# Layer 2's dynamic convolution: eight of a tile's nine products made two at a time

**Trace summary.** How to read it: one execution, slowest core, us unless ns; L and a number is a source line. 1 busy time by engine, 2 the same in 40 slices (tenths; PEclk the granted TensorE clock), 3 DMA queues, 4 the chain that set the end, 5 groups by cost and what they waited for, 6 DMA issues and landing times. The chain is left out here.

```text
span 1070.4 us, 12960 instructions; the slowest of 8 cores (1059.3 to 1070.4 us)
## 1 busy us (share of the span) xinstructions
PE 900.4 (84%) x4698; PEld 689.6 (64%) x4698; DVE 727.3 (68%) x1043; ACT 357.6 (33%) x542; POOL 370.7 (35%) x258
## 2 busy tenths in 40 slices
PE   0567898999676999999999994886599986989995
PEld 0455698999635888877887882335144435979992
DVE  3799969877248488889987435113999982997006
ACT  3378749574075241222111110001801112761000
POOL 0000000000000006767777506200877862983005
PEclk9989999899877999999999997899999996895558
DMA  8000000000341000000000008300601113000005
GB/s 174 0 1 1 1 1 2 1 1 1 89 99 42 1 1 1 1 1 1 0 1 1 2 1 111 45 1 23 229 21 43 44 44 109 1 1 2 1 1 158
DMA packets 41872, 33.50 MB, mean 31 GB/s; under 512 B 22257, under 2 KB 39889, under 8 KB 40178
## 3 DMA queue, kind: packets, MB, share of 16 engines
q1 hardware_dynamic: 40034, 32.20, 12.8%
q10 hardware_dynamic: 1776, 0.47, 0.3%
HBM read 24.27 MB, written 4.19 MB: 27 GB/s over the span
## 5 line engine op out<-in xcount | busy, mean ns | idle before, releaser
L1056 POOL TENSOR_TENSOR lines<-lines,b_PROD 128x1024 f32<-128x1024 f32 x64 | 156.7, 2448 | 123.6 <-DVE b_PROD L1157 117.2
L221 DVE TENSOR_TENSOR a_D<-a_iota,a_COORD 128x1024 f32<-128x1024 f32 x96 | 116.4, 1214 | 20.6 <-PE a_P L389 20.6
L314 ACT ACTIVATE a_D<-a_D 128x1024 f32<-128x1024 f32 x96 | 105.5, 1099 | 52.4 <-DVE a_D L221 52.2
L389 PE MATMUL a_P<-a_D 128*128 128x128 f32 x768 | 100.1, 283 | 25.1 <-DVE a_D L539 22.3
L389 PEld LDWEIGHTS a_P<-a_D 128*128 128x128 f32 x768 | 92.6, 194 | 39.7 <-DVE a_D L539 33.5
L1050 POOL MEMSET lines<- 128x1152 f32 x2 | 2.1, 1058 | 323.4 <-POOLq L58 323.4
L1157 DVE SCALAR_TENSOR_TENSOR b_PROD<-b_P,b_b3m,b_Y 128x1024 f32<-128x1024 f32 x64 | 81.8, 1281 | 29.3 <-PE b_P L1034 29.1
L940 PE MATMUL b_P<-b_G,b_W0P 128*128 128x512 f32 x288 | 92.9, 410 | 6.4 <-ACT b_W0P L845 6.4
L1652 DVE TENSOR_TENSOR WP<-d_P,g_G 128x512 f32<-128x512 f32 x144 | 90.7, 683 | 4.5 <-PE d_P L1576 3.7
L406 PE MATMUL a_P<-lines,a_XT 128*128 128x128 f32 x768 | 89.2, 280 | 4.5 <-ACT lines L320 3.1
L406 PEld LDWEIGHTS a_P<-lines,a_XT 128*128 128x128 f32 x768 | 88.7, 197 | 5.6 <-issue 5.6
(11 more groups left out here) (320 smaller groups left out, 1527.9 us busy)
## 6 DMA issues: line engine op xcount, KB each, us to landing
WP<-in_w_pairs_dram SPq DMA_DIRECT2D x4, 2080.0 KB, 13.8
a_D<-in_x_dram SPq DMA_DIRECT2D x8, 512.0 KB, 12.4
lines<-in_x_dram SPq DMA_DIRECT2D x8, 512.0 KB, 13.8
lines<-lines SPq DMA_DIRECT2D x128, 32.0 KB, 3.3
out_dram<-lines SPq DMA_DIRECT2D x4, 1024.0 KB, 5.5
WP<-in_blocks_dram SPq DMA_DIRECT2D x12, 288.0 KB, 6.8
a_XT<-in_interp_dram SPq DMA_DIRECT2D x1, 768.0 KB, 7.1
lines<-in_w_dram SPq DMA_DIRECT2D x4, 144.0 KB, 3.6
```

Source lines behind the costliest of these rows:

```text
L221: return nc.vector.tensor_tensor(D[:, g % UN], bc(iota[:, :].unsqueeze(1).unsqueeze(1), [128, 2, GR, 128]), bc(COORD[:, :, at:at + GR].uns ...
L314: nc.scalar.activation(flat(g), flat(g), ACT.Abs).then_inc(abs_ready, 1)
L389: mm = nc.tensor.matmul(P[:, ROWS[g % 4], 128 * r:128 * r + 128], D[:, g % UN, 0, r, :], D[:, g % UN, 1, r, :], start=True, stop=True)
L1056: nc.gpsimd.tensor_tensor(pair(T, p), pair(T, p), PROD[:, (p * ADDS + t - 1) % NS], ALU.add).then_inc(added, 1)
```

**Starting point.**

| | us |
|---|---|
| time before, median of 3 runs | 1069.69 |
| lowest and highest run | 1067.84, 1072.0 |
| span of the profiled execution, slowest core | 1070.4 |
| spans of the eight cores | 1059.3 to 1070.4 |
| PE busy in the span | 900.4 (84%) |
| DVE busy in the span | 727.3 (68%) |
| POOL busy in the span | 370.7 (35%) |

**Reference program.**

```python
def _dyn_conv(x, wt, k):
    n, c, h, w = x.shape
    pad = (k - 1) // 2
    xp = jnp.pad(x, ((0, 0), (0, 0), (pad, pad), (pad, pad)), mode='edge')
    wr = wt.reshape(n, c, k * k, h, w)
    out = jnp.zeros_like(x)
    for dh in range(k):
        for dw in range(k):
            out = out + xp[:, :, dh:dh + h, dw:dw + w] * wr[:, :, dh * k + dw]
    return out

wt = jax.image.resize(wt, (n, ck2, hs * 2 * DOWN, ws * 2 * DOWN), method='bilinear')
return _dyn_conv(x, wt, K)
...
x = x + _L2_conv_ref(_gn(x), ...)
```

**Change tried.** The nine taps of a tile become five units: four pairs whose two shifted views lie one fixed step apart, (0, 1), (3, 4), (6, 7) and (2, 5), and tap 8 alone. The filters of a pair are made in two adjoining banks by two matmuls, of which only the second signals. One VectorE operation of 1024 elements multiplies both banks by both views and writes both slots. The four banks are now two pairs of banks, and the eight slots four pairs of slots. GpSimd still adds the two products of a pair, and the sum of a unit now stands two units behind the filters in TensorE's order, where it stood five taps behind.

```diff
     NAP = S2 + 1
-    GROUPS = TapGroups((2, 2, 2, 2, 1))
+    UNITS = ((0, 1), (3, 4), (6, 7), (2, 5), (8,))
+    NU = len(UNITS)
...
-    LAG = 5
+    LAG = 2
...
+        def made(q):
+
+            wide = len(UNITS[q % NU])
+            return P[:, 2 * (q % 2):2 * (q % 2) + wide, :].rearrange("p s (r w) -> p s r w", r=TR)
+
+        def shifted(q):
+
+            n, taps = q // NU, UNITS[q % NU]
+            t = tile(G, n, taps[0] // 3, taps[0] % 3)
+            step = PW * (taps[-1] // 3 - taps[0] // 3) + taps[-1] % 3 - taps[0] % 3
+            return bass.AP(tensor=t.tensor, offset=t.offset, ap=[list(t.ap[0]), [max(step, 1), len(taps)], [PW, TR], [1, W]])
+
+        def product(q):
+
+            return PROD[:, 2 * (q % 4):2 * (q % 4) + len(UNITS[q % NU])]
...
-            for s in range(NT * TAPS + LAG):
-                if s < NT * TAPS:
-                    n, t = s // TAPS, s % TAPS
-                    if s >= 4:
-                        gate(pe, prod_ready, s - 3, passed)
-                    nc.tensor.matmul(P[:, s % 4, :], WT[:, (n + 1) // 2, t].rearrange("p h c -> p (h c)"), U[:, n % 2, :],
-                                     start=True, stop=True).then_inc(fil_done, 1)
...
+            for q in range(NT * NU + LAG):
+                if q < NT * NU:
+                    n, u = q // NU, q % NU
+                    if q >= 2:
+                        gate(pe, prod_ready, q - 1, passed)
+                    for j, t in enumerate(UNITS[u]):
+                        mm = nc.tensor.matmul(P[:, 2 * (q % 2) + j, :], WT[:, (n + 1) // 2, t].rearrange("p h c -> p (h c)"), U[:, n % 2, :],
+                                              start=True, stop=True)
+                    mm.then_inc(fil_done, 1)
+                if q < LAG:
                     continue
...
+                n, u = (q - LAG) // NU, (q - LAG) % NU
+                if u == NU - 1:
+                    pe.wait_ge(prod_ready, q - LAG + 1)
                 else:
-                    pe.wait_ge(added, n * GROUPS.adds + GROUPS.adds_to(t))
...
+                    pe.wait_ge(added, n * (NU - 1) + u + 1)
+                if u == 0 and n >= 2:
                     pe.wait_ge(acc_ev, n - 1)
...
+                mm = nc.tensor.matmul(P[:, 4 + n % 2, :], ident[:, :], product(q - LAG)[:, 0], start=u == 0, stop=u == NU - 1)
+                mm.then_inc(acc_done if u == NU - 1 else prod_used, 1)
...
+            for q in range(NT * NU):
+                if q % NU == NU - 1:
                     continue
...
+                gate(pool, prod_ready, q + 1, passed)
+                nc.gpsimd.tensor_tensor(product(q)[:, 0], product(q)[:, 0], product(q)[:, 1], ALU.add).then_inc(added, 1)
...
-                v.tensor_tensor(PROD[:, s % NS], bank(s % 4), tile(G, n, t // 3, t % 3), ALU.mult).then_inc(prod_ready, 1)
-                if t == 7 and n >= 1:
...
+            for q in range(NT * NU):
+                n, u = q // NU, q % NU
+                dve.wait_ge(fil_done, q + 1)
+                if q >= 4:
+
+                    n4, u4 = (q - 4) // NU, (q - 4) % NU
+                    if u4 == NU - 1:
+                        dve.wait_ge(acc_done, n4 + 1)
                     else:
...
+                        dve.wait_ge(prod_used, n4 * (NU - 1) + u4 + 1)
+                v.tensor_tensor(product(q), made(q), shifted(q), ALU.mult).then_inc(prod_ready, 1)
+                if u == NU - 2 and n >= 1:
                     total(n - 1)
```

More of the change, by code:

```diff
@@ L1570, in _ @@
             gate(pe, low_ready, NAP, passed)
-            for s in range(NT * TAPS + LAG):
-                if s < NT * TAPS:
-                    n, t = s // TAPS, s % TAPS
-                    if s >= 4:
-                        gate(pe, prod_ready, s - 3, passed)
-                    nc.tensor.matmul(P[:, s % 4, :], WT[:, (n + 1) // 2, t].rearrange("p h c -> p (h c)"), U[:, n % 2, :],
-                                     start=True, stop=True).then_inc(fil_done, 1)
-                n, t = (s - LAG) // TAPS, (s - LAG) % TAPS
-                if s < LAG or not GROUPS.is_last(t):
+            for q in range(NT * NU + LAG):
[8 more added lines that the diff above has]
+                if q < LAG:
                     continue
-                g, f = GROUPS.group(t), GROUPS.first(t)
-                if f == t:
-                    pe.wait_ge(prod_ready, s - LAG + 1)
-                else:
-                    pe.wait_ge(added, n * GROUPS.adds + GROUPS.adds_to(t))
-                if g == 0 and n >= 2:
+                n, u = (q - LAG) // NU, (q - LAG) % NU
+                if u == NU - 1:
+                    pe.wait_ge(prod_ready, q - LAG + 1)
+                else:
+                    pe.wait_ge(added, n * (NU - 1) + u + 1)
+                if u == 0 and n >= 2:
                     pe.wait_ge(acc_ev, n - 1)
-                mm = nc.tensor.matmul(P[:, 4 + n % 2, :], ident[:, :], PROD[:, (n * TAPS + f) % NS],
-                                      start=g == 0, stop=g == GROUPS.n - 1)
-                mm.then_inc(acc_done if g == GROUPS.n - 1 else prod_used, 1)
+                mm = nc.tensor.matmul(P[:, 4 + n % 2, :], ident[:, :], product(q - LAG)[:, 0], start=u == 0, stop=u == NU - 1)
+                mm.then_inc(acc_done if u == NU - 1 else prod_used, 1)
             gate(pe, sum_ready, 1, passed)
@@ L1608, in _ @@
                 ins.then_inc(low_ready, 1)
[L1609 to L1612, removed]
+            for q in range(NT * NU):
+                if q % NU == NU - 1:
                     continue
-                gate(pool, prod_ready, s + 1, passed)
-                nc.gpsimd.tensor_tensor(PROD[:, f % NS], PROD[:, f % NS], PROD[:, s % NS], ALU.add).then_inc(added, 1)
+                gate(pool, prod_ready, q + 1, passed)
+                nc.gpsimd.tensor_tensor(product(q)[:, 0], product(q)[:, 0], product(q)[:, 1], ALU.add).then_inc(added, 1)
         @block.vector
@@ L1638, in total @@
                                        ).then_inc(acc_ev, 1)
[L1640 to L1649, removed]
-                    else:
-                        dve.wait_ge(prod_used, n8 * (GROUPS.n - 1) + GROUPS.group(t8) + 1)
-                v.tensor_tensor(PROD[:, s % NS], bank(s % 4), tile(G, n, t // 3, t % 3), ALU.mult).then_inc(prod_ready, 1)
-                if t == 7 and n >= 1:
+            for q in range(NT * NU):
[5 more added lines that the diff above has]
+                        dve.wait_ge(acc_done, n4 + 1)
+                    else:
+                        dve.wait_ge(prod_used, n4 * (NU - 1) + u4 + 1)
+                v.tensor_tensor(product(q), made(q), shifted(q), ALU.mult).then_inc(prod_ready, 1)
+                if u == NU - 2 and n >= 1:
                     total(n - 1)
-                if n == 2 and t == 3:
+                if n == 2 and u == 1:
                     dve.wait_ge(acc_ev, 1)
```

**Forecast.** It took VectorE and TensorE as both full, and after the change a path through GpSimd's add, with TensorE waiting in each tile, as the bound. 0.64 us over 16 tiles, 10 us, added to 1069.7 gave 1080 us, between 1071 and 1087.

**Outcome.** The kernel now needs 1.4% more time.

| | us |
|---|---|
| kernel before, median of 4 runs beside it | 1070.85 |
| changed kernel, median of 4 runs | 1084.69 (1082.81 to 1085.08) |
| ratio, with its 95% interval | 1.0136 (1.0115 to 1.0156) |
| profiled execution of the changed kernel, slowest core | 1082.9 |

The change makes the kernel 1.4% slower. The table compares the two profiled executions; "stage" is the time on each core from the first filter matmul to the start of the last small step of layer 2.

What follows compares the result with a forecast made beforehand.

Steps and rivals of the forecast that it cites:

- both engines were full: In the stretch where the change acts, VectorE (6.23 us a tile) and TensorE (some 6.2 us) are both full; product gain near nothing.
- The 0.04 us a tile: Most that a cheaper VectorE product could gain per tile, since TensorE's matmuls all stay.
- a path steps round the lone tap: Across two tiles, three links of 4.15 us and one TensorE step of 1.29 make 13.74 us, 6.87 a tile.
- The size of a link: Pair's filters and hand-over 0.63 us, product 1.28, hand-over 0.05, GpSimd's add 1.28, hand-over 0.05, sum's passes 0.86: 4.15 us.
- its slow side: Weight loads laid open behind each wait could add 0.1 us a link, making the time 1084 us.
- The sum: Each tile takes 6.87 us, 0.64 more than 6.23; over 16 tiles 10 us, all on the path to the next layer.
- The other side of the prediction: Short lone unit lets TensorE catch up each tile; its 6.2 us sets the pace, 1069 us; within 0.5% had chance 0.19.

**Why the prediction was right, and where its terms were off.**

The forecast was 1080 us, between 1071 and 1087, slower by over 0.5% with chance 0.75. Measured were 1084.69 us, 1.36% above before.

**The main cause.** In the changed kernel the sum of a pair stands too close behind its filters in TensorE's order. Filters, product, GpSimd's add and the sum take 4.32 us, and TensorE has only 3.87 us of its own work until it comes to the filters that stand behind that sum. So it waits in each tile, and a tile takes 7.13 us on average instead of 6.23. With the sums put one unit later and nothing else altered the tile is at 6.23 us again and the kernel at 1.0021 times the time of before (0.9978 to 1.0065). With GpSimd's adds made over half the elements, and so 0.54 us shorter, it is at 6.36 us. Of the 0.90 us a tile, the shorter distance alone made 0.35 (the kernel before with its sums four taps behind instead of five took 6.58 us a tile). The other 0.55 came with the products handed on two at a time, together with the still shorter distance of three taps where the lone tap lies between. Pairs alone cost nothing in the steady stretch: with the sums one unit later the same pairs give 6.23 us.

**That both engines were full, so that a cheaper product could give nothing.** Right. With the sums three units behind, VectorE has four wide products and one single one per tile, and the tile still takes 6.23 us, with TensorE busy all through: four pairs at 1.29 us and the lone tap at 1.07 us are 6.23 us. The fixed costs that VectorE saves, two products in 1.26 us from start to start against 1.21 us for a wide one, are under 0.1 us a pair and buy no time while TensorE is full. The 0.04 us a tile that the prediction still allowed came from rounding TensorE's work to 6.2 us.

**That a path steps round the lone tap: three links and one TensorE step in two tiles.** Right. The forecast was 3 x 4.15 + 1.29 = 13.74 us for two tiles, and the trace shows 14.26 us, with a sum waiting for an add at the places that this path gives: 3 x 4.32 + 1.29 = 14.25 us with the link as measured. This is the step which decided the forecast, beside the rival of a lone tap that catches up: the mean of four links of pairs and one of the lone tap (about 2.0 us, without an add), (4 x 4.15 + 2.0) / 5 = 3.7 us for three units, would have come to TensorE's own 6.2 us and to no change.

**The size of a link.** Off by 0.17 us. The product took 1.23 us and not 1.28. The hand-over from VectorE to GpSimd took 0.17 us and not 0.05 (a product that starts at 834.33 us ends at 835.56, and the add starts at 835.73); the 0.05 had no row behind it. Each sum behind a wait took 0.96 us and not 0.86, and its weight load, which starts 0.21 us ahead of the matmul in the full stream (833.91 and 834.13), starts with it here (both at 832.73). That the 0.10 us goes there is argued and not shown. That last term was named in the prediction on its slow side, as 0.1 us a link and 1084 us. But 0.1 us a link is 0.15 us a tile and 2.4 us over 16 tiles, which makes 1082 and not 1084, so that 1084 is also what was measured is luck.

**The start.** Not counted. The first total comes 14.8 us after the first filter matmul and not 11.9, which is 2.9 us of the stage's 15.4. The granted clock is part of it (window, its length, PE and PEld busy, DVE, ACT, POOL, then the clock). Before:

```profile
776.70:778.70 2.00, 2.00 (x5) 0.48 (x6) 1.42 (x3) 0.00 (x0) 0.00 (x0) 0.50 0.00 0
778.70:780.70 2.00, 1.83 (x4) 0.69 (x4) 2.00 (x4) 0.00 (x0) 1.96 (x2) 0.50 0.00 0
780.70:782.70 2.00, 2.00 (x7) 0.75 (x6) 1.80 (x4) 0.00 (x0) 1.85 (x3) 1.00 0.00 0
```

After:

```profile
780.50:782.50 2.00, 1.84 (x4) 0.38 (x4) 0.97 (x1) 0.00 (x0) 0.00 (x0) 0.50 0.00 0
782.50:784.50 2.00, 1.26 (x3) 0.39 (x4) 1.94 (x3) 0.00 (x0) 1.57 (x2) 0.50 0.00 0
784.50:786.50 2.00, 2.00 (x3) 0.55 (x4) 0.67 (x1) 0.00 (x0) 2.00 (x2) 0.50 0.00 0
786.50:788.50 2.00, 2.00 (x6) 1.05 (x5) 1.29 (x2) 0.00 (x0) 0.14 (x1) 0.86 0.00 0
```

TensorE ran at the lower of its two levels, 1.2 GHz, for 4 us of the stage before and for over 6 us after, and it stood idle in between: 1.26 us busy of 2.00 in the second window. The kernel with its sums one unit later tells the clock from the waits, as the clock rose at different times on its cores. On core 7, where the first filter matmul starts at 774.0 us:

```profile
776.00:778.00 2.00, 1.44 (x4) 0.45 (x5) 1.94 (x3) 0.00 (x0) 1.53 (x2) 0.64 0.00 0
778.00:780.00 2.00, 2.00 (x7) 0.62 (x6) 2.00 (x3) 0.00 (x0) 2.00 (x2) 1.00 0.00 0
```

On core 6, where it starts at 774.9 us:

```profile
778.90:780.90 2.00, 2.00 (x4) 0.77 (x3) 1.44 (x2) 0.00 (x0) 2.00 (x3) 0.50 0.00 0
780.90:782.90 2.00, 2.00 (x6) 0.92 (x6) 0.88 (x2) 0.00 (x0) 1.00 (x1) 0.87 0.00 0
```

On core 7 the clock is up within 4 us, as in the kernel before, and the first total comes after 11.6 us, against 11.5 to 11.9 us on the cores of the kernel before. On core 6 it rises after 6 to 8 us, as in the changed kernel (0.87 and 0.86 in the same window), and the first total comes after 12.8 us. So of the 2.9 us about 1 us goes with the later clock, and about 2 us, from 12.8 to 14.8, with the place of the sums. This is an estimate from three cores. The Trainium skill, "TensorE: Matmul & The Clock Gate", section "What's actually happening", says that the idle state is the throttled one and that activity releases the throttle. The rows agree in that TensorE worked for some microseconds at 1.2 GHz before each rise; why the clock rose sooner on one core than on another no run here shows.

**The sum.** From the first total to the last the kernel took 103.4 us instead of 90.9: 0.90 us more in each of fourteen full intervals, while the last one is 3.6 us in both. With 2.9 us at the start these 12.5 us are the stage's 15.4 us. The prediction had 0.64 over 16 tiles, 10 us. The link (0.26 us more in each of fourteen intervals, 3.6 us) and the start (2.9 us) were too small, and two intervals too many (1.3 us) took a little of that back; together they make the 5 us by which it fell short.

**The other side of the prediction,** that the short lone tap would let TensorE catch up in each tile and leave 1069 us. It does not at this distance. The full pace of 6.23 us a tile comes back one unit further on, where a link of 4.32 us has at least 4.9 us of TensorE's work beside it (three pairs and the lone tap).

**What to carry to other kernels.**

Merging two operations into one saves a fixed cost on one engine and doubles the grain at which work is handed on; in a closed path over several engines the second can cost more than the first gives. Take the path in units: add filters, product, hand-overs, add and sum, and compare it with the work that the engine which closes the path has between the two places in its order. Where units differ, look for the worst closed path, which may step round the short ones, and not for the mean; and when units are made larger, set the distance anew from that sum.

**What the runs showed of the hardware.**

- A multiplication from PSUM over two adjoining banks of 512 float32 columns took 1225 ns, and one over a single bank 680 ns, so 1024 elements cost 135 ns less than twice 512. Start to start two single ones took 1.26 us (nine in 5.71 us, of which 0.68 is the last one), and wide ones 1.21 us (three in 3.65 us at the start of the stage, of which 1.23 is the last), so some 0.05 us is won per pair. Made by two operations of 512, the tile was 0.1 us longer.
- GpSimd's add of two float32 operands took 1271 ns over 512 elements and 727 ns over 256. The Trainium skill, "GPSIMD Engine Reference", section "3.1 Elementwise — side-by-side cycle accounting", gives a ratio of 1.96 to VectorE for 2048 elements; here 1271 against VectorE's 680 ns over 512 elements, a multiplication that reads PSUM, is 1.87.
- A float32 sum of two passes (0.86 us start to start in a full stream) took 0.96 us when it had to wait for its operand. Its weight load started no earlier than its matmul there (both at 832.73).
- After 1.2 GHz the granted clock reached 2.4 GHz within 4 us of the first filter matmul on one core and after more than 6 us on another, with the same kernel in the same execution; the first total came 1.2 us later on the second.
